# GpSimd's rotary additions as one instruction with a backward operand, and the decay of carried keys as multiply, add zero

**Profiler page.** The page is one execution under the profiler, slowest core; times in us unless marked ns, Lnnn a source line. Parts: engine busy times, 40 slices in busy tenths (PEclk is TensorE's granted clock), DMA queues, the critical chain, the costliest instruction groups (busy, mean ns, idle before and its releaser), DMA issues. The chain is left out here.

```text
span 6521.8 us, 142043 instructions
## 1 busy us (share of the span) xinstructions
PE 5578.1 (86%) x49788; PEld 3877.4 (59%) x49788; DVE 5012.8 (77%) x6239; ACT 3769.5 (58%) x6856; POOL 3423.8 (52%) x2170
## 2 busy tenths in 40 slices
PE   3688888888888868998998999986888888888888
PEld 1455555555555546777777777764555555555555
DVE  4677777777777776887887888886778877778777
ACT  2455545554455536777777777763555555555554
POOL 1667667766666752210210211125777777777777
PEclk7899999999999989999999999998999999999999
DMA  1122121212212120000000000001221222121212
GB/s 37 46 51 65 45 60 50 65 50 56 51 49 67 49 52 2 2 3 2 3 3 1 3 3 1 1 18 55 51 68 45 67 51 65 48 68 49 64 51 61
DMA packets 184952, 257.28 MB, mean 39 GB/s; under 512 B 54984, under 2 KB 79940, under 8 KB 182468
## 3 DMA queue, kind: packets, MB, share of 16 engines
q1 hardware_dynamic: 184516, 251.14, 14.9%
HBM read 44.44 MB, written 1.05 MB: 7 GB/s over the span
## 5 line engine op out<-in xcount | busy, mean ns | idle before, releaser
L1116 DVE TENSOR_TENSOR f_prod<-ps,f_tab 128x2048 f32<-128x2048 f32 x394 | 901.4, 2288 | 459.7 <-ACT f_sq L948 448.5
L758 PE MATMUL ps<-f_wqkv,f_xs 128*128 128x512 f32 x2360 | 1186.8, 627 | 61.5 <-issue 38.1
L1284 POOL TENSOR_TENSOR f_stat<-f_stat,minus_half 128x16 f32<-128x16 f32 x394 | 1154.2, 2929 | 32.8
L1275 POOL TENSOR_TENSOR f_qk<-f_prod 128x512 f32<-128x512 f32 x394 | 504.0, 1279 | 764.5 <-DVE f_prod L1116 592.2
L1128 DVE TENSOR_TENSOR f_qk<-f_qk,f_stat 128x1024 f32<-128x1024 f32 x392 | 706.9, 1813 | 190.0 <-POOL f_stat L1284 188.5
L1765 DVE TENSOR_REDUCE b_mx<-ps 128x1 f32<-128x512 f32 x1028 | 685.6, 688 | 200.0 <-PE ps L1494 193.8
L1641 ACT ACTIVATE b_p_hi<-ps 128x512 fp32r<-128x512 f32 x1024 | 614.3, 600 | 285.0 <-PE ps L1502 273.1
L1760 DVE TENSOR_TENSOR b_p_lo<-ps,b_p_hi 128x512 fp32r<-128x512 f32 x1024 | 684.7, 683 | 53.1 <-ACT b_p_hi L1641 50.5
L1844 POOL TENSOR_TENSOR b_both<-b_qkv 128x1024 f32<-128x1024 f32 x36 | 68.2, 1894 | 1243.5 <-ACT b_qkv L1626 1243.5
L1502 PE MATMUL ps<-ident,b_pr 128*128 128x128 f32 x4096 | 639.0, 279 | 86.2 <-DVE b_p_lo L1760 64.8
L948 ACT ACTIVATE f_sq<-ps 128x1024 f32<-128x1024 f32 x394 | 404.0, 1025 | 521.8 <-PE ps L758 521.8
(11 more groups left out here) (195 smaller groups left out, 11252.0 us busy)
## 6 DMA issues: line engine op xcount, KB each, us to landing
f_vbd<-f_vtok SPq DMA_DIRECT2D x1176, 128.0 KB, 2.3
f_vbd<-f_vtok SPq DMA_DIRECT2D x784, 64.0 KB, 2.0
f_wqkv<-in_Wqkv SPq DMA_DIRECT2D x14, 1536.0 KB, 8.1
f_wo<-in_Wo SPq DMA_DIRECT2D x12, 512.0 KB, 4.0
f_tabs<-in_tabs SPq DMA_DIRECT2D x2, 2048.0 KB
f_w<-in_W SPq DMA_DIRECT2D x12, 341.0 KB, 3.0
f_w<-in_W SPq DMA_DIRECT2D x24, 64.0 KB
b_w<-in_b_Wkv SPq DMA_DIRECT2D x18, 64.0 KB, 2.0
```

The lines of the kernel that those rows point to most:

```text
L758: last = pe.matmul(dst[:, 512 * half:512 * half + 512], xs[:, j * P:(j + 1) * P], w, start=True, stop=True)
L1116: v.tensor_tensor(prod[u][:], src.unsqueeze(2).broadcast_to([P, H, 2, DH]), tab[j % 2][:, u].unsqueeze(1).broadcast_to([P, H, 2, DH]), ALU ...
L1284: pool.tensor_tensor(st, st, minus_half[:, 0:H], ALU.pow).then_inc(rinv.sem, 1)
```

**Starting point.**

| what | value |
|---|---|
| time, median of 3 runs | 6526.33 us (6523.06 to 6526.98) |
| span of the profiled execution | 6521.8 us |
| PE busy | 5578.1 us, 86% |
| DVE busy | 5012.8 us, 77% |
| ACT busy | 3769.5 us, 58% |
| POOL (GpSimd) busy | 3423.8 us, 52% |
| POOL L1284, the power, x394 | 1154.2 us, 2929 ns each |
| POOL L1275, the first half's addition, x394 | 504.0 us, 1279 ns each |

**Reference program.**

```python
for i in range(DEPTH):            # 6
    x = attn_layer(shift_tokens(x), Wqkv[i], q_scale[i], k_scale[i], Wo[i]) + x
    x = ffn_layer(shift_tokens(x), ln_g[i], ln_b[i], W1[i], b1[i], W2[i], b2[i]) + x
...
def rotate_half(x):
    x1, x2 = jnp.split(x, 2, -1)
    return jnp.concatenate([-x2, x1], -1)
...
# in attn_layer, 16 heads of 64, windows of 32 tokens
q = l2norm(q) * qs
k = l2norm(k) * ksc
q = q * cos * scale + rotate_half(q) * sin * scale
k = k * cos * inv + rotate_half(k) * sin * inv
out = local_attention(q, k, v)    # a window sees its own keys and those of the window before
```

**Modification.** The two additions of 128x512 become one of 128x1024. Its first operand and its output walk the 64 columns of a head as 2 parts of 32; its second operand starts 32 columns on and steps to its second part by -32. The decay's `tensor_scalar` has a second operation, an addition of 0.0. Waits and signals are the same.

```diff
@@ rotate
-        pool.tensor_tensor(dst[:, :, 0:half], src[:, :, 0, 0:half], src[:, :, 1, half:], ALU.add)
-        pool.tensor_tensor(dst[:, :, half:], src[:, :, 0, half:], src[:, :, 1, 0:half], ALU.add) \
+        plain = src[:, :, 0, :].rearrange("p h (s c) -> p h s c", s=2)
+        straight = src[:, :, 1, :].rearrange("p h (s c) -> p h s c", s=2)
+        (row, rows), (head, heads), (part, parts), (one, n) = straight.ap
+        swapped = bass.AP(straight.tensor, straight.offset + half,
+                          [(row, rows), (head, heads), (-part, parts), (one, n)])
+        pool.tensor_tensor(dst[:].rearrange("p h (s c) -> p h s c", s=2), plain, swapped, ALU.add) \
             .then_inc(rotated.sem, 1)
@@ previous_keys
         pool.tensor_scalar(kT[j % 2][:, :, :, 0:WIN], kT[1 - j % 2][:, :, :, P:P + WIN], decay[:, 0:1],
-                           None, ALU.mult).then_inc(k_prev.sem, 1)
+                           0.0, ALU.mult, ALU.add).then_inc(k_prev.sem, 1)
```

**Forecast.** The prediction took TensorE to bound the window stacks, except where two joined GpSimd rotations hold the chain once a turn. 0.2 us x 2 x 48 gave 19 us, from 6526 to 6507 us, range 6468 to 6535 us.

**Outcome.** New time over old: 1.0024, so close to no change.

The kernel became slower by a little. With the change it takes 6534.22 us (median of 11 runs, 6521.63 to 6544.96) against 6523.06 us before (11 runs, 6504.0 to 6531.2); the ratio is 1.0024 with a 95% interval of 1.0013 to 1.0036. By the ratio that is about 16 us, between 8 and 23; the two medians lie 11.2 us apart.

A forecast was written before the change was run, and what follows sets the result against it.

The forecast's parts named there:

- Where the time is bound: Window stacks: TensorE carries most of the chain; once a turn it passes GpSimd's two joined rotations, in 48 turns.
- What the merge saves: GpSimd's rotary addition: one instruction start fewer per pair, about 2.5 to 2.35 us; gain put at 0.2 us.
- The collision: Second half's extra microsecond in the chain, 2.21 against 1.28 us: a collision with VectorE, met by the merged instruction too.
- The decay: GpSimd's decay of the keys: 2.31 us on average, left at that, mostly in slack and hardly in the chain.
- The way to the other side: Backward step makes GpSimd's merged addition 1 us slower: 96 us, kernel about 6622 us; slower by over 0.2%: chance 0.17.

**Why the prediction was wrong.**

The prediction said 6507 us (6468 to 6535) for a kernel of 6526 us, faster by 19 us. It became slower by 0.24%, about 16 us by the ratio (8 to 23). The main cause: GpSimd's rotary addition and VectorE's normalising product, which multiplies two inputs in SBUF, hold each other off while one of them runs, and the merge made GpSimd's instruction 2.38 us long instead of 1.27. VectorE's normalising product rose from 1813 to 2240 ns on average. With the merge alone the kernel took 6531.97 us (ratio 1.0021, 1.0004 to 1.0039); with the full change but the addition cut into two instructions of 8 heads it took 6525.71 us (0.9986, 0.997 to 1.0002), and the product was back at 1818 ns.

- **Where the time is bound.** The prediction said that once in a turn the chain of waits leaves TensorE and goes through two joined rotations of GpSimd (a rotation is the rotary addition of one of q and k). In the kernel before it does, and with four instructions to a rotation instead of two the power came 0.3 us later (4.08 against 3.78 us after the rotation's start) and a turn of the second stack took 85.4 instead of 84.5 us, so GpSimd's length does count there. With the merge the chain took another way at this place, through VectorE's product to TensorE.
- **What the merge saves.** It said 0.2 us a rotation, from one start fewer. Its own rows give less, 2.5 us for a pair less 2.35, or 0.14 us for a start; with 0.15 the sum is 14 us and not 19. Measured, from the start of an undisturbed rotation to the clamp behind it: 2.35 us instead of 2.48 (medians of 198 each), so 0.13 us, and 0.12 us where VectorE collides (3.66 against 3.78, to the start of the power). Right in kind, rounded up in size.
- **The collision: the step that failed.** The prediction put it as "a collision with VectorE that the merged instruction meets as well", and so left it out of the difference. It looked at GpSimd's side alone. The cost to GpSimd is indeed the same, about 1 us, only moved: the clamp behind the merged addition took 1.23 instead of 0.25 us, where before the second half had taken 2.25 instead of 1.27. But VectorE's product begins 0.14 us after the addition and waits to its end, 3.33 us in all instead of 2.22. In the trace this happens three times a turn (144 of the 392 products take 3.31 to 3.38 us; before, as many took 2.20 to 2.29; at one of the three the addition itself had first waited for another product), and VectorE's products take 3.5 us more per turn (167.6 us over 48 turns). Half of that is time for which VectorE had waited for GpSimd's power before (104.6 instead of 188.5 us in all), and more of it goes into its other pauses. But TensorE's wait behind VectorE's addition of the attention output rose from 26.8 to 64.4 us in the second stack, and the turn from 84.5 to 85.0 us.
- **The decay.** The prediction left it at its length and out of the sum. Its length was wrong: with a second operation it takes 0.70 us at its shortest instead of 1.57. Out of the sum it belonged: with it alone the second stack's 23 turns took 1944.60 us against 1944.42. One of a turn's four decays ended earlier only for the addition behind it to take 0.89 us longer beside VectorE's product, and the others left GpSimd idle for longer. The whole kernel then took 6521.27 us (ratio 0.998, 0.9962 to 0.9999); if that is a gain it lies outside the second stack, and that is open.
- **The way to the other side.** The prediction priced an addition made 1 us slower by the operand's backward step. It is not slower: a 512-element piece with the backward operand takes 1.27 us, as long as a plain half, and two pieces beside a collision take 3.49 us together, the two halves before 1.27 and 2.25 us.

The Trainium skill, SBUF — State Buffer, "Who interferes with whom", says that a VectorE instruction with two SBUF inputs contends with a GpSimd instruction that reads SBUF, and calls the shared pair an exclusive lock. The trace agrees: 3.33 us instead of 2.22 for the product beside the longer addition. It also says there that a VectorE instruction with at most one SBUF input, outside the two-port modes, does not contend. The trace agrees: the division of the context, which reads PSUM and a column of sums, took 1.23 us in the middle of a merged addition, and 1.21 to 1.23 us wherever it ran.

What stays open is the first stack. The 11 us of the second stack lie inside the 8 to 23 us of the ratio, so the whole times don't tell whether the first adds to the loss. In the two traces its first 22 turns took 1982.74 us after and 1992.47 before, although TensorE's wait behind the attention output rose there too (26.5 to 64.4 us); the granted clock was 0.95 against 0.93. Its turns scatter by several us in every kernel, and no run parts the clock from the waits.

**What to carry to other kernels.**

Before merging two GpSimd instructions, look at what VectorE runs beside them: if it has two SBUF inputs, the gap between them is where VectorE gets in, and a start saved (0.1 us) can cost it the length of the second (1.1 us). Where an instruction's mean is well over its undisturbed time, look up the collision from both engines, since a change of either's length moves the wait to the other. Cut GpSimd's work near VectorE into pieces as long as VectorE can spare, no shorter: here, in the second stack, two were better than one and than four.

**What the runs showed of the hardware.**

- A GpSimd `tensor_scalar` of 512 elements with a column as scalar took 1.57 us with one operation and 0.70 us with two (multiply, add 0.0), each at its shortest: no decay of any trace ran without VectorE's product beside it, and these began 0.1 us ahead of it. Where the product was already running they took 2.54 and 1.66 us.
- VectorE's normalising product beside that decay took 1640 ns with the long form and 1652 ns with the short one, though the decay began 0.13 and 0.11 us ahead of it in either case: the extra length of the long form did not hold VectorE up. So the whole length of an instruction is not what excludes in every form; for the additions it was, of 0.73, 1.27 and 2.37 us: the product beside them took 1.68, 2.22 and 3.33 us.
- A negative step in an operand of GpSimd's addition cost nothing that can be seen: undisturbed, two pieces of 512 elements with it took 2.49 us from their start to the clamp, the two plain halves 2.48 (medians).
